# Earlier moments, affinity, routing and buffer clear in a fused attention and mixture-of-experts kernel

## The diff under test

- The turn of the fourth batch leaves the tasks: it stands in the prologue behind the first row of maxima, and its moments are taken on VectorE right behind the third batch's, ahead of the first low parts.
- The affinity is the task of step 0 and its turning that of step 1. Routing starts at step 5 (before 7), and the sends at step 12 (before 15).
- 15 groups of maxima stand ahead of the steps (before 16); the second unit's row of maxima is treated like the others'.
- The clear of the sorted buffer is issued behind three weights in the prologue, and six weights (before four) are loaded there.
- ScalarE clears both rest pairs of the query buffer first; VectorE copies the first batch's turned rows and clears the values' buffer, which GpSimd did.

```diff
-    ROUTE_AT = (7, 8, 9, 11, 12, 13, 14)
-    PREFIX_AT = 10
-    SEND_AT = 15
-    VALUES_AT = (7, 26, 38)
+    ROUTE_AT = 5
+    PREFIX_AT = ROUTE_AT + 2
+    SEND_AT = ROUTE_AT + 7
+    VALUES_AT = (6, 26, 38)
-    SENDS = (2, 2, 2, 1)
-    SENT_AT = SEND_AT + 8
-    EARLY_WEIGHTS = 4
+    SENDS = (2, 1, 1, 2)
+    SENT_AT = SEND_AT + 10
+    EARLY_WEIGHTS = 6
+    CLEAR_BEHIND = 3
-    FIRST = ITEMS + 4
-    SECOND_ROW_AT = 2
+    FIRST = ITEMS + 3
-        return FIRST + PER_STEP * t + min(t, 4) + ...
+        return FIRST + PER_STEP * t + min(t, 5) + ...
-        for at, kind in ((0, "x_turn"), (1, "affinity"), (6, "aff_turn")):
-            if t == at:
-                tasks.append((t, kind, 0))
+        if t in (0, 1):
+            tasks.append((t, ("affinity", "aff_turn")[t], 0))
 # SyncE
             for w in range(EARLY_WEIGHTS):
+                if w == CLEAR_BEHIND:
+                    sp.wait_ge(pre_made, 2)
+                    sp.dma_start(z_dram.rearrange("(j p) r -> p j r", p=P), zs).then_inc(z_cleared, 16)
                 load_weights(w)
...
-                if u == 0:
-                    sp.wait_ge(pre_made, 2)
-                    sp.dma_start(z_dram.rearrange("(j p) r -> p j r", p=P), zs).then_inc(z_cleared, 16)
                 if u == 2:
-                    for w in range(EARLY_WEIGHTS, E - 2):
-                        load_weights(w)
 # TensorE
             task("max_t", 0)
+            turn_x(3)
             for n in range(ITEMS, first_item(0)):
...
-                    if j == (1 if t == SECOND_ROW_AT else 3):
+                    if j == 3:
 # VectorE
+            nc.vector.memset(vp[:], 2.0).then_inc(vp_set, 1)
+            dve.wait_ge(vp_set, 1)
+            nc.vector.memset(vp[:, 0:2 * QT * H // 2 * VB].rearrange("p (n t w) -> p n t w", t=3, w=VW)[:, :, 1, :], 0.0
+                             ).then_inc(vp_set, 1)
...
+            dve.wait_ge(xnT_full, 1)
+            nc.vector.tensor_copy(xnT[:, 0:S], bank(0)).then_inc(xnT_done, 1)
             first_moments(2)
+            first_moments(3)
             dve.wait_ge(hmask_made, 1)
...
             direct_k_low(3, bank(1))
-            first_moments(3)
             maxima(ITEMS)
 # ScalarE
-            clear_q(1, 0, 1)
-            turned_x(0)
+            clear_q(1)
+            clear_q(2)
...
             place_m(0)
-            for part in range(2):
-                clear_q(2, part, 4)
+            turned_x(3)
...
-                if t in (0, 1):
-                    clear_q(2, 2 + t, 4)
 # GpSimd: was vp's two memsets, kst, rstd 0 1 2, norm 1 2, rstd 3, norm 3, then zs
+            nc.gpsimd.memset(zs[:, :, 0:D], 0.0).then_inc(pre_made, 1)
+            nc.gpsimd.iota(zs[:, :, D:ROW].bitcast(I32), ...).then_inc(pre_made, 1)
+            pool.wait_ge(pre_made, 2)
+            first_rstd(0)
+            pool.wait_ge(rstd_done, 1)
+            nc.gpsimd.memset(raw(kst[96:97, 0, :, :]), 1.0).then_inc(kst_ones, 1)
+            pool.wait_ge(kst_ones, 1)
+            first_rstd(1)
+            first_rstd(2)
+            norm(1)
+            first_rstd(3)
+            norm(2)
+            norm(3)
```

More of the change, by code:

```diff
@@ L110, in first_item @@
     def first_item(t):
-        return FIRST + PER_STEP * t + min(t, 4) + min(max(0, (t - FFN_AT // 2) // 2), AHEAD - FIRST - 4)
+        return FIRST + PER_STEP * t + min(t, 5) + min(max(0, (t - FFN_AT // 2) // 2), AHEAD - FIRST - 5)
     def maxima_known(u):
@@ L253, in build @@
         vp_set = sem("vp_set")
-        qst_zero = [sem(f"qst_zero{pair}") for pair in (1, 2)]
+        qst_zero = sem("qst_zero")
         kst_ones = sem("kst_ones")
@@ L423, in place_q @@
                 if pair < QRING // 2:
-                    sp.wait_ge(qst_zero[pair - 1], (1, 4)[pair - 1])
+                    sp.wait_ge(qst_zero, pair)
                 else:
@@ L486, in turn_x @@
             def turn_x(b):
-                dst = bank((0, 1, PV, MISC)[b])
+                dst = bank((0, 1, PV, PV)[b])
                 if b >= 1:
@@ L491, in turn_x @@
                     pe.wait_ge(kd_done, 2)
+                if b == 3:
+                    pe.wait_ge(xnT_done, 3)
                 for c in range(QT):
@@ L495, in turn_x @@
                     mm = nc.tensor.transpose(dst[:, P * c:P * (c + 1)], xn[:, QT * b + c, :], ident[:])
-                mm.then_inc(misc_full if b == B - 1 else xnT_full, 1)
+                mm.then_inc(xnT_full, 1)
             def project(dst, w, b):
@@ L573, in weighted @@
                     pe.wait_ge(v_done, 1)
-                    pe.wait_ge(xnT_done, B - 1)
+                    pe.wait_ge(xnT_done, B)
                 elif kt == 0 and g == 0:
@@ L590, in task @@
                 dst = bank(MISC)
-                if kind == "x_turn":
-                    turn_x(B - 1)
-                    return
                 if kind == "max_t":
@@ L819, in task @@
                 m = number[kind, arg]
-                if kind in ("x_turn", "max_t", "affinity", "aff_turn", "on_turn", "values") or (kind == "wo" and arg < B - 1):
+                if kind in ("max_t", "affinity", "aff_turn", "on_turn", "values") or (kind == "wo" and arg < B - 1):
                     return
@@ L1041, in _ @@
                         maxima(n)
-                if t in ROUTE_AT:
-                    routing(ROUTE_AT.index(t))
+                if ROUTE_AT <= t < ROUTE_AT + 7:
+                    routing(t - ROUTE_AT)
                 if t >= TABLES_AT:
@@ L1118, in turned_x @@
                 act.wait_ge(xnT_full, b + 1)
-                nc.scalar.activation(xnT[:, S * b:S * (b + 1)], bank((0, 1, PV)[b]), ACT.Copy).then_inc(xnT_done, 1)
+                nc.scalar.activation(xnT[:, S * b:S * (b + 1)], bank((0, 1, PV, PV)[b]), ACT.Copy
+                                     ).then_inc(xnT_done, 1)
             def high_part(b, which, src):
@@ L1161, in task @@
                     nc.scalar.activation(mT[:, arg % 2, :], src[0:4 * QT, 0:P], ACT.Copy).then_inc(misc_empty, 1)
-                elif kind == "x_turn":
-                    act.wait_ge(misc_full, m + 1)
-                    nc.scalar.activation(xnT[:, S * (B - 1):S * B], src, ACT.Copy).then_inc(misc_empty, 1)
                 elif kind == "values":
@@ L1227, in second_norm, with clear_q @@
                 nc.scalar.activation(zrow[:, c, 0:D], xn[:, c, :], ACT.Copy, scale=rstd2[:, c:c + 1]).then_inc(z_done, 1)
[L1229 to L1233, removed]
+            def clear_q(r):
+                dst = qst[:, 2 * r:2 * r + 2, :, :, :].rearrange("p u s j q -> p (u s j q)")
+                nc.scalar.activation(dst, oneF[:, 0:1].broadcast_to([P, 8 * S]), ACT.Copy, scale=0.0
+                                     ).then_inc(qst_zero, 1)
             act.wait_ge(consts_set, 1)
-            clear_q(1, 0, 1)
-            turned_x(0)
+            clear_q(1)
+            clear_q(2)
             direct_q_high(0, bank(4))
@@ L1280, in _ @@
                 u, kt = divmod(t, QT)
-                if t >= 1 and t - 1 != SECOND_ROW_AT:
+                if t >= 1:
                     for kind, arg in tasks_at(t - 1):
@@ L1289, in _ @@
                     for kind, arg in tasks_at(t - 1):
-                        if j == 0 and t >= 1 and kind == "max_t" and t - 1 != SECOND_ROW_AT:
+                        if j == 0 and t >= 1 and kind == "max_t":
                             place_m(arg)
-                    if t == SECOND_ROW_AT and j == 0:
-                        task("max_t", 1)
-                        place_m(1)
-                if t in (0, 1):
-                    clear_q(2, 2 + t, 4)
                 if t == NORMS_AT:
@@ L1301, in _ @@
                     second_norm(c)
-                if t == ROUTE_AT[1]:
+                if t == ROUTE_AT + 1:
                     act.wait_ge(amax_done, 1)
@@ L1387, in sent @@
                 return min(NT, units * sum(SENDS) + sum(SENDS[:kt]))
[L1389 to L1402, removed]
             nc.gpsimd.memset(zs[:, :, 0:D], 0.0).then_inc(pre_made, 1)
```

## The computation

```python
xn = layernorm(x)                                   # x: 4 x 512 x 128, float32
q, k, v = heads(xn @ Wq.T), heads(xn @ Wk.T), heads(xn @ Wv.T)      # 16 heads of 8
attn = where(|i - j| <= 128, q k^T / sqrt(8), -inf)
s = softmax(attn) v, heads joined, @ Wo.T
aff = xn @ centroids.T                              # 8 experts
assign = argmax(aff); alpha = sigmoid(aff[assign])
y = xn + relu(LN_e(xn) @ w1[e].T + b1[e]) @ w2[e].T + b2[e]         # e = assign
out = x + s * silu(alpha * y + (1 - alpha) * xn)
```

## Baseline

| what | value |
|---|---|
| time, median of 3 runs | 248.35 us (246.76 to 255.54) |
| the profiled execution's own time, and its span | 245.95 us, 244.2 us |
| PE busy | 223.1 us (91%) |
| ACT busy | 173.1 us (71%) |
| DVE busy | 163.4 us (67%) |
| POOL busy | 140.9 us (58%) |
| chain that ended last | PE 72%, ACT 7%, DMA 7%, DVE 4% |

### Its profile

One profiled execution on the slowest core, in us unless ns is written; L12 is line 12 of the kernel. 1 busy time (PEld: TensorE's weight loads), 2 busy tenths in 40 slices (PEclk: granted clock), 3 DMA queues, 4 the chain that ended last, 5 costly groups with the idle time before them and its releaser, 6 DMA issues.

```text
span 244.2 us, 5383 instructions
## 1 busy us (share of the span) xinstructions
PE 223.1 (91%) x1743; PEld 159.8 (65%) x1743; DVE 163.4 (67%) x421; ACT 173.1 (71%) x442; POOL 140.9 (58%) x188
## 2 busy tenths in 40 slices
PE   7899788898589979999999999998999999999973
PEld 7446565465356546686599999996567666665432
DVE  4678855658659899657777767676766577763503
ACT  8357567688547746786678776778587797888861
POOL 8780789452316888872425454645635857864640
PEclk9999979999979999999999999999999999999998
DMA  6910000687973483629101111012953110104101
GB/s 187 377 34 23 17 8 1 100 81 155 136 198 107 101 122 94 211 74 236 30 13 34 34 35 43 32 37 76 218 93 84 39 46 4 35 11 133 44 0 46
DMA packets 31513, 20.44 MB, mean 84 GB/s; under 512 B 13072, under 2 KB 28560, under 8 KB 31488
## 3 DMA queue, kind: packets, MB, share of 16 engines
q1 hardware_dynamic: 29728, 17.43, 31.7%
q0 software_dynamic: 1248, 2.57, 3.5%
q10 hardware_dynamic: 512, 0.13, 0.3%
HBM read 9.74 MB, written 5.13 MB: 61 GB/s over the span
## 4 chain that ended last, share of the span: by engine, by line
PE 72%; ACT 7%; DMA 7%; DVE 4%; SPq 3%; issue 3%; POOL 2%; ACTq 0%; DVEq 0%
PE ps L564 15%; PE ps L580 13%; PE ps L541 11%; PE ps L641 8%; PE ps L653 8%; DMA qst<-mT 6%; SPq L414 3%; ACT probs L1140 3%; PE ps L699 3%; PE ps L503 2%; PE ps L499 2%; POOL xn L1370 1%; PE ps L659 1%; PE ps L515 1%; DMA qst<-qhl 1%
## 5 line engine op out<-in xcount | busy, mean ns | idle before, releaser
L1140 ACT ACTIVATE probs<-ps 128x256 f32<-128x256 f32 (+1 forms) x256 | 98.9, 446 | 42.0 <-PE ps L564 39.7
L816 DVE TENSOR_REDUCE mneg<-ps 128x1 f32<-128x320 f32 (+1 forms) x192 | 91.7, 529 | 37.8 <-PE ps L541 36.8
L564 PE MATMUL ps<-qst,kst 97*128 97x256 f32 (+1 forms) x256 | 89.1, 367 | 5.1 <-DMA qst<-mT 4.2
L564 PEld LDWEIGHTS ps<-qst,kst 97*128 97x128 f32 x256 | 48.2, 193 | 41.0 <-ACT probs L1140 22.0
L541 PE MATMUL ps<-kst,qst 96*128 96x320 f32 (+2 forms) x256 | 65.1, 305 | 1.7 <-DVE mneg L816 0.5
L1345 POOL TENSOR_SCALAR_AFFINE_SELECT probs<-probs 128x512 f32<-128x512 f32 x48 | 31.4, 654 | 38.7 <-ACT probs L1140 38.2
L541 PEld LDWEIGHTS ps<-kst,qst 96*128 96x128 f32 x256 | 45.9, 194 | 7.1 <-DVE mneg L816 2.6
L580 PE MATMUL ps<-probs,vp 128*32 128x256 f32 (+1 forms) x512 | 48.0, 450 | 0.7 <-POOL probs L1351 0.5
L1351 POOL TENSOR_SCALAR_AFFINE_SELECT probs<-probs 128x512 f32<-128x512 f32 x48 | 31.1, 647 | 14.8 <-ACT probs L1140 14.6
L1356 POOL DMA_INDIRECT f_dram<-ysb,dest x23 | 22.4, 975 | 25.2 <-DVE ysb L927 25.2
L641 PE MATMUL ps<-zT,pool_ws 128*128 (+1 forms) x184 | 24.5, 276 | 0.3 <-ACT khl L1198 0.3
(11 more groups left out here) (144 smaller groups left out, 246.1 us busy)
## 6 DMA issues: line engine op xcount, KB each, us to landing
wall<-in_w_ffn_dram SPq DMA_DIRECT2D x8, 514.0 KB, 5.0
qst<-qhl SPq DMA_DIRECT2D x84, 32.0 KB
kst<-khl SPq DMA_DIRECT2D x9, 256.0 KB, 6.7
xn<-in_x_dram SPq DMA_DIRECT2D x8, 256.0 KB, 3.1
z_dram<-pool_ws SPq DMA_DIRECT2D x1, 1483.5 KB, 11.4
pool_ws<-z_dram SPq DMA_DIRECT2D x1, 1483.5 KB, 7.8
zrow<-f_dram SPq DMA_DIRECT2D x4, 256.0 KB, 4.1
wall<-in_b_dram SPq DMA_DIRECT2D x1, 512.0 KB, 5.9
```

What stands on the lines that cost most here:

```text
L564: nc.tensor.matmul(ps[:, st_bank(n), 0:P * (hi - lo)], kst[0:97, b % 2, g, P * kt:P * (kt + 1)], qst[0:97, u % QRING, P // QB * lo:P // QB ...
L816: nc.vector.tensor_reduce(dst, src, AX.X, ALU.max, negate=True).then_inc(s_max, 1)
L1140: nc.scalar.activation(probs[:, t % RING, j, 0:P * (hi - lo)], ps[:, st_bank(n), 0:P * (hi - lo)], ACT.Exp, scale=SCALE).then_inc(exp_done, 1)
```

## Forecast, written ahead of the run

TensorE, busy in 91% of the span, was taken as the bound. Removing 9.4 us of waits and slow clock and adding about 0.7 us nets 8.7 us: 248.35 - 8.7 = 239.6 us, range 234.5 to 244.5.

## Timing with the edit

New time over old: 0.963, so faster.

| | before | after |
|---|---|---|
| time, median of 4 runs | 248.07 us (246.76 to 255.54) | 238.41 us (238.08 to 238.84) |
| the profiled execution's own time, and its span | 245.95 us, 244.2 us | 238.08 us, 236.3 us |
| PE busy | 223.1 us (91%) | 217.8 us (92%) |
| DVE busy | 163.4 us | 166.3 us |
| ACT busy | 173.1 us | 172.1 us |

The time fell to 0.963 of before (95% interval 0.958 to 0.967). The two profiled executions differ by 7.87 us, the medians by 9.66 us, because the profiled execution of before is faster than all four of its timed ones. Where a ratio of two kernels is given, it compares the executions that lie within 1.5% of the fastest of each kernel, as the granted clock lengthens the others.

A forecast was written before the change was run, and what follows sets the result against it.

The forecast's parts named there:

- the rival: In the run with the clear put back: the twelve query transfers caused the long wait; time within 0.7 us of 238.4 us.
- 1.8 and 1.4 us of waits: TensorE's waits for the fourth batch's normalised rows (1.8 us) and ScalarE's affinity copy (1.4 us), both to be removed.
- 1.5 us of half clock: Estimated loss in each slice at a granted clock of about 0.7 behind a long wait; counted twice.
- The terms removed: TensorE's waits and slow-clock losses in the changed stretch: 1.8 + 1.4 + 3.2 + 2 x 1.5 = 9.4 us.
- 3.2 us of wait for the row: TensorE's wait for the DMA-placed row of maxima, sent at 60.7 us while the clear was in flight; to be removed.
- The term added: About 0.7 us: fourth moments and one turned copy now precede VectorE's first lows.
- the way to the other side: Prologue: clear and weights delay the first row of maxima some 7 us, clock drops, about 249 us; chance of slower 0.05.
- the group of maxima less ahead: One group less ahead of the steps: work moved, not removed, counted as nothing.
- The warning: Prologue: first row of maxima waits some 7 us behind clear and weights, clock drops, about 249 us; slower had chance 0.05.
- The sum: Removed 9.4 us, added about 0.7 us: net about 8.7 us, nearly all on TensorE's path.

## Afterwards

### Why the prediction was right

**The main cause** is that the sorted buffer's clear no longer meets a unit's row of maxima in the DMA engines. Before, the row landed 7.4 us after its issue; TensorE waited 3.2 us for it and then ran 3.4 us at half clock. In the kernel after it lands in 2.1 us and TensorE does not wait. With the clear moved into the prologue and nothing else of the change, the kernel took 243.6 us on a chip where the kernel before took 255.5 us and the whole change 239.6 us. With the clear alone put back to its old place, the rest of the change kept, it took 255.1 us, no better than the kernel before on that chip (252.8 us), where two variants of the kernel after with the clear in the prologue took 239.8 and 240.2 us; the row then landed in 7.7 us and TensorE waited 3.5 us. The twelve query transfers that run beside that row were the rival; they run in the kernel after too, and it does not wait. In the two profiled executions this cause is worth 4.85 us, about as much as the second; it is the times on the other chips that make it the main one: on one of them the clear alone brings 11.9 us of the change's 15.9 us, by the medians.

**The second cause** is the fourth batch's moments and the affinity, off the way of the first steps. The prediction had 1.8 and 1.4 us of waits and 1.5 us of half clock there, 4.7 us; steps 0 to 3 became 5.2 us shorter. With the moments alone moved, step 4 began 3.34 us earlier than before and the affinity's wait of 1.4 us stayed. That the rest, about 2 us, is the affinity's is inferred: it was not moved alone.

**The terms removed**: 3.2 us of wait for the row and 1.5 us of half clock, 4.7 us in the prediction, measured 4.85 us in steps 11 to 13. Together with the first steps that is 10.05 us, against 9.4 us predicted.

**The term added was mis-sized.** The prediction put 0.7 us for the fourth moments and one copy ahead of VectorE's first low parts. Measured were 2.3 us: 1.66 us by the first score, and 0.65 us given back up to step 11, where step 4 alone became 1.2 us longer and TensorE waits 1.3 us instead of 0.3 us for the low part of the next batch's keys. The moments themselves cost nothing there: moved alone, they let the first score come at 27.20 us instead of 27.39 us. The 1.66 us have two parts. With four weights in the prologue instead of six the first row of maxima lands in time and the first score comes at 28.49 us; so 1.10 us are the prologue's own lateness, and 0.56 us the row's late landing, for which TensorE waits 0.58 us. The prediction named such a landing as the way to the other side, but had nothing for it in its sum. Of the prologue's lateness it had not named the main part: GpSimd's memset of a row of ones now runs while VectorE normalises the first batch, which takes 2.48 us instead of 1.11 us. With the memset moved it took 1.08 us, and the row, sent 1.72 us later than before in the kernel after, was sent 0.99 us earlier again. The 0.65 us belong to neither the moments nor the clear, as step 4 stays at 3.43 and 3.44 us with either moved alone; they come of the rest of the change, such as the group of maxima less ahead that the prediction put at nothing, and no run separates them.

**The warning** was that clear and weights are still in the DMA engines when the first row of maxima is sent, and that TensorE then waits as it did for the later row, some 7 us with a fall of the clock behind it, for about 249 us in all. It came true in some executions. In the first profiled one of the kernel after TensorE waited 0.58 us; in one on another chip the row landed after 5.4 us, TensorE waited 2.67 us and then worked at half clock, the gain of the first steps was gone by step 4, and with a second fall of the clock later the time was 247.45 us. The clear itself had landed by then, at 23.1 and 24.3 us against the row's issue at 25.7 and 25.6 us; what was still in flight were the last weights, issued behind it, which landed at 26.7 us in the first of these executions. With the clear out of the prologue, or with four weights there instead of six, the row landed in 1.9 us and TensorE did not wait: it takes both. With four weights the first score came 0.56 us earlier, but a later row then met the other two and TensorE waited 1.33 us for it.

**The sum** was 8.7 us; the two profiled executions differ by 7.9 us, and the medians by 9.7 us. In the profiled pair the removed terms were 0.65 us too low and the added ones 1.6 us too low. That the medians differ by more is likely the granted clock, whose falls make the times of the kernel before lie anywhere from 245.6 to 260.0 us on the chips of the experiments; that the predicted 239.6 us lies so close to the measured 238.41 us is to that extent luck. The prediction took one short stretch at half clock for each stall, as one profiled execution showed it; with the clear put back, a stall of 3.5 us was followed by 13.6 us at half clock. Why a stretch lasts 3.4 us in one execution and 13.6 us in another is open.

### What to carry to other kernels

A large transfer that nobody waits for is priced by the small ones it shares the DMA engines with: look for a small transfer on TensorE's path that is issued within the large one's time in flight, and move the large one to where none is. Here a stall of 3.2 us and what followed it were worth 4.85 us in one pair of executions, and one of 3.5 us 9.45 us in another, by the length of the stretch at half clock behind it; one profiled execution shows only one of the prices. When work moves into a prologue, look at what runs beside it there, on the DMA engines and between GpSimd and VectorE, in more than one execution: the first row of maxima cost 0.58 us in one and 2.67 us in another.

### What the runs showed of the hardware

- Four VectorE normalisations of 128x128 took 1.11 us with no memset beside them and 2.48 us when GpSimd's memset of one partition (1.80 us, from 6.67 to 8.47 us) began just behind the first of them; with the memset elsewhere they took 1.08 us. One partition was enough for that. The Trainium skill, "SBUF — State Buffer", section "Who interferes with whom", says that a tensor_scalar such as this one can enter a mode of VectorE that also uses a pair of ports shared with GpSimd, and that the instruction issued first then keeps the pair for its whole length while the other engine's stands still; the trace agrees: the longest of the four took 1.91 us instead of 0.35 us, and the four together 1.37 us longer, most of the memset's 1.80 us.
- A transfer of 8 KB on ScalarE's queue lands 1.8 us after its issue as a rule; beside the clear on SyncE's queue it landed 7.4 us after its issue in the kernel before, and 7.7 us with the clear put back; with the clear elsewhere 2.1 and 1.9 us.
- Stalls of nearly the same length, 3.2 and 3.5 us, were followed by 3.4 us and by 13.6 us at half clock, and behind one of 3.0 us (with the moments alone moved) the granted clock stayed at 1.00 from 62 to 82 us. Two waits of 0.9 and 1.0 us in one execution of the kernel after were followed by 13.5 us at half clock, and two of 0.91 and 0.86 us in another by none. How long the stall is does not settle how long the clock is low.
